# Eight cores, attention and expert layers in one kernel: x copied to the output in DRAM, projections added by accumulating transfers, and the first 512 tokens taken through alone

## The chip, the cores and the metric

One Trainium2 chip; the same program runs on all 8 of its cores, each on its own 2048 tokens. A core has TensorE (PE, matmuls; PEld is its weight load), VectorE (DVE), ScalarE (ACT), GpSimd (POOL) and SyncE (SP), each with its own in-order instruction stream, and 16 DMA engines. SP issues plain transfers on a hardware queue (q1 in the rows); POOL issues on a software queue (q0) the ones that cast, gather or accumulate. The metric is the device time of the slowest core in microseconds (us), the median over runs.

## The reference, cut to what matters

```python
xn = layernorm(x)                                   # (2048 tokens, 1024) a core
q, k, v = split(xn @ w_qkv.T + b_qkv)               # 16 heads of 64
attn = softmax(q @ k.T / 8)                         # windows of 256 queries, 512 keys around them
a = (attn @ v) @ w_proj.T + b_proj
logits = xn @ gate_w.T + gate_b                     # 8 experts
top_v, top_i = top_k(logits, 2); w = softmax(top_v)
h = (xn @ w0[e].T + b0[e]) * silu(xn @ w1[e].T + b1[e])
f = sum over the two chosen e of  w * (h @ w2[e].T + b2[e])
out = x + a + f
```

## The kernel before

A list written out by hand, `build_order`, sets one order of work items, and each engine's program walks it and does its part. Tokens come in 16 tiles of 128 (`ti`), four tiles to a chunk. Items: `LS` (statistics of a tile, DVE), `NW` (1/sigma for some tiles, DVE), `LN` (normalise a tile to bf16 `xnr`, ACT; SP then writes it to `xn_scratch` in DRAM for the expert stage), `XT` (eight PE transposes into `xnT`, emptied by ACT), `V` (half of a tile's values: eight 512-column matmuls L384, emptied by DVE L848), `QK c,p,0/1` (queries or keys of head pair p for a chunk: eight matmuls L400, emptied by DVE into `qr` or by ACT into `kr`), `LG`/`LT`/`RT1`..`RT3` (router), `OHB`/`OH`/`TAB` (one-hot matmuls and then the tables of token indices), `PROJ ti,h` (projection of half a tile, L448 and L452).

Attention runs over 64 units `u` (window u // 8, head pair u % 8). A unit is the scores `S` of the next unit, then its `fill[u]` items, then `AV u` (PE, then a reciprocal and a product on DVE). What is not attention sits in `fill` as work for PE between scores and values.

The residual: SP loads x tiles into four SBUF buffers `ob` (`load_res`), DVE adds each projection into its buffer (L961), and SP writes the buffer to `out`. Before it loads the next residual tile into a buffer, SP waits for the write of the old one, and it does these steps one after the other in its own order. DVE waits for the residual tile (`d_xres`) before it empties a `PROJ`.

POOL loads `wv` and `wqk` at the start; after `TAB` it issues three gathers of rows of `xn_scratch`, and then the first expert block's weights: three `wex<-wa` (2048 KB each in SBUF, cast from float32), three `wex<-wb` (1024 KB), `sa` (2048 KB), each held until attention has reached a unit (`s_av`), and `sb` (1024 KB), held until the writes out of `ob2` and `ob3` have landed, which lie in the same place. The expert stage is 39 blocks of 128 tokens. PE starts a block's first hidden matmuls (L561) when weights and bias seeds are there; ACT waits before its first `Silu` until all tiles of `ob` are written out, and then each block's results are added to `out` by an accumulating scatter (L1190). POOL issues a later block's weights (`rows`) as PE gets through the block before.

```python
            g.wait_ge(s_h0, 4 * b + 2)
            rows(wad[s1][0], wa_in[0], idx_k[(1, 0)], b, d_a[0])
```

Of the kernel before, what the change touches and what calls it, by code (L numbers as in the profile page):

```python
# [19 lines left out]
NW = 8  # L20
# [18 lines left out]


def build_order():
    o = [("LS", 0), ("NW", 0, 1), ("LN", 0), ("XT", 0), ("LS", 1), ("LS", 2), ("NW", 1, 2), ("V", 0, 0)]
    o += [("LN", 1), ("LN", 2), ("XT", 1), ("XT", 2), ("LS", 3), ("LS", 4), ("NW", 3, 2), ("LN", 3), ("LN", 4)]
    o += [("V", 1, 0), ("V", 2, 0), ("LS", 5), ("LS", 6), ("V", 0, 1), ("V", 1, 1), ("LS", 7), ("NW", 5, 3)]
    o += [("V", 2, 1), ("XT", 3), ("XT", 4), ("LN", 5), ("LN", 6), ("V", 3, 0), ("V", 4, 0), ("V", 3, 1), ("V", 4, 1)]
    o += [("XT", 5), ("LN", 7), ("XT", 6), ("V", 5, 0), ("XT", 7), ("V", 6, 0), ("V", 5, 1), ("V", 6, 1)]
    o += [("V", 7, 0), ("V", 7, 1), ("GS",)]
    for p in range(NP):
        o += [("QK", 0, p, 0), ("QK", 0, p, 1)]
    fill = {u: [] for u in range(64)}  # L50
    for p in range(8):
        fill[p].append(("LG", p))
        if p:
            fill[p].append(("LT", p - 1))
    for i in range(4):
        fill[2 * i + 1] += [("QK", 1, i, 0), ("QK", 1, i, 1)]
        fill[i] += [("LS", 8 + i)] + ([("NW", 8, 4)] if i == 3 else [])
        fill[3 + i] += [("LN", 8 + i)]
        fill[4 + i] += [("XT", 8 + i)]
# [3 lines left out]
    fill[8] = [("LT", 7)] + fill[8] + [("NW", 12, 4), ("RT1",), ("V", 8, 0)]  # L63
    fill[9] += [("RT2",), ("V", 8, 1), ("V", 9, 0)]
    fill[10] += [("V", 9, 1), ("RK",), ("GW", 0)]
    fill[11] += [("GW", 1), ("GW", 2), ("GW", 3), ("V", 10, 0)]
    fill[12] += [("V", 10, 1), ("V", 11, 0)]
    fill[13] += [("V", 11, 1)]
    fill[14] += [("PROJ", 0, 0), ("PROJ", 0, 1)]
    fill[15] += [("PROJ", 1, 0), ("PROJ", 1, 1)]  # L70
    for p in range(8):
        fill[16 + p] += [("QK", 2, p, 0), ("QK", 2, p, 1)]
        fill[32 + p] += [("QK", 3, p, 0), ("QK", 3, p, 1)]
    for i in range(9):
        fill[16 + min(i, 7)] += [("RT3", i)]
    for i in range(4):
        fill[18 + i] += [("LN", 12 + i)]
        fill[19 + i] += [("XT", 12 + i)]
    for i in range(8):
        fill[24 + i] += [("V", 12 + i // 2, i % 2)]  # L80
# [4 lines left out]
    fill[25] += [("OH", 0)]  # L85
    fill[26] += [("OHB", 1)]
    fill[28] += [("OH", 1)]
    fill[29] += [("OHB", 2)]
    fill[33] += [("OH", 2)]
    fill[34] += [("OHB", 3)]  # L90
    fill[36] += [("OH", 3)]
# [23 lines left out]
EARLY = GUSE[("GS",)]  # L115
# [5 lines left out]
def build_program():  # L121
# [67 lines left out]
    XSO = [64 * KB, 68 * KB, 160 * KB, 164 * KB] + [72 * KB + i * 4 * KB for i in range(4)]  # L189
# [148 lines left out]
    def gbank(it):  # L338
        return gb8[GBANK[GUSE[it]]]
# [270 lines left out]
    def dve_program(v):  # L610
# [201 lines left out]
        for it in ORDER:  # L812
# [288 lines left out]
    def sp_program(q):  # L1101
# [6 lines left out]
        def load_res(ti):  # L1108
            q.dma_start(out=ob[OBI[ti]][:], in_=x_in[ti * 128:(ti + 1) * 128, :]).then_inc(d_xres[OBI[ti]], 16)

        load_x(0)
        q.dma_start(out=cf[:], in_=cf_in[:]).then_inc(d_cf, 16)
        for ti in range(1, 3):
            load_x(ti)
        q.dma_start(out=bvb[:], in_=bv_in[None, :].partition_broadcast(128)).then_inc(d_bvb, 16)
        for ti in range(3, 8):
            load_x(ti)
        for it in ORDER:
            n = it[0]
            if n == "LN":  # L1120
                ti = it[1]
                q.wait_ge(s_ln, ti + 1)
                q.dma_start(out=xn_hbm[ti * 128:(ti + 1) * 128, :],
                            in_=xnr[nplace(ti)][:]).then_inc(d_xn8 if ti < 8 else d_xn[ti % 2], 16)
                if 8 <= ti < 12:
                    load_x(ti + 4)
            elif n == "V" and it[1:] == (6, 1):
                q.wait_ge(s_g, GUSE[it] + 1)
                load_xT(0)
                load_xT(1)  # L1130
            elif n == "QK" and it[1] == 0 and it[3] == 0 and it[2] >= 4:
                q.wait_ge(s_g, GUSE[it] + 1)
                load_x(it[2] + 4)
            elif n == "LG" and it[1] + 2 < 8:
                q.wait_ge(s_g, GUSE[it] + 1)
                load_xT(it[1] + 2)
            elif n == "RT1":
                load_res(0)
                load_res(1)
            elif n == "PROJ" and it[2] == 1:  # L1140
                ti = it[1]
                q.wait_ge(s_gd, GCNT[GUSE[it]])
                if ti == 2:
                    q.wait_ge(s_ln, NT)
                    load_res(4)
                    load_res(5)
                q.dma_start(out=out_hbm[ti * 128:(ti + 1) * 128, :], in_=ob[OBI[ti]][:]).then_inc(d_o[OBI[ti]], 16)
                nt = [j for j in range(ti + 1, NT) if OBI[j] == OBI[ti]][:1]
                for j in nt:
                    q.wait_ge(d_o[OBI[ti]], obcount(ti))  # L1150
                    load_res(j)
# [183 lines left out]
```

## Time and profile before

| what | value |
|---|---|
| median of 3 runs | 1428.49 us (1424.48 to 1429.18) |
| the profiled execution's own time | 1431.48 us |
| its span on the slowest core (core 3) | 1429.9 us (others from 1393.7) |
| PE busy | 1276.0 us, 89% of the span |
| DVE, ACT, POOL busy | 699.1, 458.8, 413.3 us |
| transfers on the software queue q0 | 139.89 MB, 57.7% of 16 engines |
| transfers on the hardware queue q1 | 38.98 MB, 8.4% of 16 engines |

How to read it: PE is busy most of the time, but the time is set stage by stage. The stages of core 3 are the first one (to 96.7 us, when the first scores start), attention (to about 450 us), the passage to the expert stage (first L561 at 481.7 us) and the 39 blocks.

### The profile page before, as it was taken

The numbers are of one execution on the slowest core, as the hardware profiler recorded it, in microseconds if no ns is written. First come the engines' busy times: TensorE is split into PE (matmuls) and PEld (weight loads), VectorE is DVE, ScalarE is ACT, GpSimd is POOL, SyncE is SP. The second block draws the span as 40 slices with busy tenths as digits, with TensorE's granted clock in tenths as the row PEclk, the third lists the DMA queues.
The fourth block names the chain that finished last, engine by engine and source line by source line (L and its number), as shares of the span: only waits on it lengthen the run. The fifth ranks groups of instructions, "written<-read, shape, count | busy, mean of one in ns | idle before, by whom it ended". The sixth has DMA issues, their size and how long they took to land.

```text
span 1429.9 us, 27538 instructions; the slowest of 8 cores (1393.7 to 1429.9 us)
## 1 busy us (share of the span) xinstructions
PE 1276.0 (89%) x7530; PEld 618.0 (43%) x7530; DVE 699.1 (49%) x3290; ACT 458.8 (32%) x624; POOL 413.3 (29%) x402
## 2 busy tenths in 40 slices
PE   2899899889986899899988899999898999899996
PEld 1444344444443444344444444444444444444442
DVE  4426667887675544344443334444344444344441
ACT  2323335533463123232322223232222232233232
POOL 1000000000100144343543344444344454444442
PEclk9999999999998999999999999999999999999998
DMA  9925602211499759797789878889999489823122
GB/s 215 192 90 187 162 1 75 89 45 46 105 180 194 183 100 182 133 183 122 134 141 168 142 121 141 148 142 162 178 164 176 83 165 177 140 37 46 23 31 45
DMA packets 65640, 180.64 MB, mean 126 GB/s; under 512 B 39319, under 2 KB 39447, under 8 KB 55392
## 3 DMA queue, kind: packets, MB, share of 16 engines
q0 software_dynamic: 54704, 139.89, 57.7%
q1 hardware_dynamic: 10800, 38.98, 8.4%
q8 instruction: 79, 1.29, 0.4%
q14 instruction: 57, 0.47, 0.1%
HBM read 1034.90 MB, written 33.03 MB: 747 GB/s over the span
## 4 chain that ended last, share of the span: by engine, by line
PE 55%; DMA 34%; DVE 5%; issue 3%; DVEq 1%; ACT 0%; POOL 0%; SPq 0%; POOLq 0%; ACTq 0%
PE ps L561 25%; DMA wex<-wa,idx_k 17%; PE psav L537 11%; DMA sa<-wa,idx_s 6%; PE psg L400 6%; DMA out<-ob 4%; DMA wex<-wb,idx_k 3%; PE psg L452 3%; PE psg L408 2%; PE psg L384 2%; DMA xs<-x 2%; PE psg L548 1%; PE ps L384 1%; DMA ob<-x 1%; PE ps L478 1%
## 5 line engine op out<-in xcount | busy, mean ns | idle before, releaser
L561 PE MATMUL ps<-wex,xTb 128*128 x1872 | 433.4, 386 | 30.3 <-DMA wex<-wa,idx_k 30.3
L987 DVE STREAM_SHUFFLE ps<-cb 128x128 f32<-128x128 f32 x1248 | 285.4, 291 | 3.9 <-issue 1.1
L561 PEld LDWEIGHTS ps<-wex,xTb 128*128 128x128 bf16 x1872 | 181.7, 99 | 233.0 <-issue 46.3
L987 DVE LOAD_MASK_SELECT ps<-cb x1248 | 17.3, 14 | 499.6 <-ACT sil L1090 483.3
L537 PE MATMUL psav<-wex,acT 128*128 x936 | 223.7, 382 | 13.9 <-DMA wex<-wb,idx_k 13.8
L1063 ACT ACTIVATE acT<-psg 128x512 bf16<-128x512 bf16 x156 | 92.8, 595 | 364.0 <-PE psg L548 364.0
L1177 POOL DMA_INDIRECT wex<-wa,idx_k x114 | 114.0, 1000 | 240.9 <-PE ps L561 221.8
L1050 ACT ACTIVATE exp<-ps,c_shift 128x1024 bf16<-128x1024 f32 (+1 forms) x128 | 128.7, 1057 | 121.2 <-PE ps L478 120.6
L1090 ACT ACTIVATE sil<-ps 128x512 bf16<-128x512 f32 x156 | 93.2, 597 | 221.2 <-PE ps L561 221.2
L561 PE MATMUL ps<-sa,xTb 128*128 128x512 bf16 x624 | 142.5, 382 | 12.0 <-DMA sa<-wa,idx_s 10.5
L1177 POOL DMA_INDIRECT wex<-wb,idx_k x114 | 113.0, 991 | 118.6 <-PE psav L537 105.3
L537 PEld LDWEIGHTS psav<-wex,acT 128*128 128x128 bf16 x936 | 90.5, 98 | 117.5 <-issue 18.4
L400 PE MATMUL psg<-xnT,wqk 128*128 128x512 bf16 x512 | 116.9, 383 | 5.7 <-DVE vr L848 3.9
L968 DVE RECIPROCAL rc<-psav 128x256 f32<-128x256 f32 x64 | 112.2, 1754 | 18.3 <-PE psav L506 17.5
L1009 DVE TENSOR_TENSOR act<-ps,sil 128x512 bf16<-128x512 f32 x156 | 107.7, 690 | 25.3 <-PE ps L561 10.9
L1182 POOL DMA_INDIRECT xr<-xn_scratch,tok_g x39 | 39.2, 1006 | 230.5 <-PE psg L400 220.2
L561 PEld LDWEIGHTS ps<-sa,xTb 128*128 128x128 bf16 x624 | 59.5, 98 | 78.6 <-issue 14.9
L400 PEld LDWEIGHTS psg<-xnT,wqk 128*128 128x128 bf16 x512 | 48.3, 98 | 66.0 <-issue 12.9
L537 PE MATMUL psav<-sb,acT 128*128 128x512 bf16 x312 | 73.7, 379 | 0.0
L1177 POOL DMA_INDIRECT sa<-wa,idx_s x38 | 37.6, 990 | 118.1 <-PE ps L561 109.0
L1190 POOL DMA_INDIRECT out<-yb,tok_s x39 | 62.9, 1612 | 19.3 <-issue 10.0
L548 PEld LDWEIGHTS psg<-id_bf,act 128*128 128x128 bf16 x624 | 48.5, 99 | 37.5 <-issue 1.7
(198 smaller groups left out, 1045.6 us busy)
## 6 DMA issues: line engine op xcount, KB each, us to landing
xs<-x SPq DMA_DIRECT2D x16, 512.0 KB, 6.0
xTc<-xTc SPq DMA_DIRECT2D x8, 1024.0 KB, 6.0
ob<-x SPq DMA_DIRECT2D x16, 512.0 KB, 4.4
out<-ob SPq DMA_DIRECT2D x16, 512.0 KB, 5.7
wex<-wa POOLq DMA_DIRECT2D x3, 2048.0 KB, 21.3
xn_scratch<-xnr SPq DMA_DIRECT2D x16, 256.0 KB, 8.6
wqk<-wqk POOLq DMA_DIRECT2D x4, 1024.0 KB, 26.5
wex<-wb POOLq DMA_DIRECT2D x3, 1024.0 KB, 37.2
```

Source lines behind the costliest of these rows:

```text
L400: m = t.matmul(ps[:], wqk[p][:, o:o + 128], xnT[c % 2][:, k * 512:(k + 1) * 512], start=k == 0, stop=k == 7)
L537: m = t.matmul(psav[h][:], acT[s % 3][:, j * 128:(j + 1) * 128], rhs, start=nn == 0 and j == 0, stop=nn == 3 and j == 3)
L548: m = t.transpose(psg[0][:].bitcast(BF16)[:, j * 128:(j + 1) * 128], act[s % 2][:, j * 128:(j + 1) * 128], id_bf[:])
L561: m = t.matmul(dst, xTb[b % 2][:, k * 128:(k + 1) * 128], rhs, start=False, stop=k == 7, skip_group_check=True)
L968: v.reciprocal(rc[u % 2][:], psav[u % 2][:, 256:512])
L987: m = v.stream_shuffle(bank[:, q * 128:(q + 1) * 128], cb[b % 2][:], [lane] * 32)
L1009: v.tensor_tensor(act[s % 2][:], ph0[s % 2], sil[s % 2][:], ALU.mult).then_inc(s_act, 1)
L1050: s.activation(out=e3, in_=p3, func=AF.Exp, bias=c_shift[:], scale=1.0 / 8.0).then_inc(s_exp, 1)
L1063: s.activation(out=acT[q % 3][:], in_=psg[0][:].bitcast(BF16)[:, 0:512], func=AF.Copy).then_inc(s_at, 1)
L1090: s.activation(out=sil[q % 2][:], in_=ph1[q % 2], func=AF.Silu).then_inc(s_sil, 1)
L1177: g.indirect_dma_start(out=out, out_offset=None, in_=table[:], in_offset=bass.IndirectOffsetOnAxis(ap=idx[:, b:b + 1], axis=0), bounds_che ...
L1190: g.indirect_dma_start(out=out_hbm[:], out_offset=bass.IndirectOffsetOnAxis(ap=tok_s[:, b:b + 1], axis=0), in_=yb[b % 2][:], in_offset=Non ...
```

## The change

Three things. First, the start: x tiles 0 to 3 are loaded first, the weight loads of `wv` and `wqk` wait for less, and tiles 4 to 7 are loaded only after the second normalised tile is written. Only tiles 0 to 3 have their `V` items ahead of `QK 0`; tiles 4 to 7 are normalised and transposed among the `QK 0` items, and all later `V` items move to later units. `OHB`, `OH` and `TAB` move later too. Second, `out` starts as a copy of x, written by eight DRAM-to-DRAM transfers of 1024 KB on SP's queue in units 8 to 22. Third, `load_res` and the plain writes go; DVE copies a projection into `ob` without adding, and POOL adds the buffer to `out` by an accumulating transfer (`add_out`), on the queue that carries the weights.

```diff
+    o += [("GS",), ("V", 0, 0), ("LN", 1), ("LN", 2), ("XT", 1), ("XT", 2), ("LN", 3), ("V", 1, 0), ("V", 2, 0)]
+    o += [("XT", 3), ("V", 3, 0), ("V", 0, 1), ("V", 1, 1), ("V", 2, 1), ("LS", 4), ("LS", 5), ("V", 3, 1)]
+    o += [("LS", 6), ("LS", 7), ("NW", 4, 4)]
+    late = {0: [("LN", 4), ("LN", 5)], 1: [("XT", 4), ("LN", 6)], 2: [("XT", 5), ("LN", 7)], 3: [("XT", 6)], 4: [("XT", 7)]}
...
-        o += [("QK", 0, p, 0), ("QK", 0, p, 1)]
+        o += [("QK", 0, p, 0), ("QK", 0, p, 1)] + late.get(p, [])
...
+    for u, ti, h in ((5, 4, 0), (6, 4, 1), (12, 7, 0), (13, 7, 1), (14, 8, 0), (15, 8, 1), (17, 9, 0), (19, 9, 1),
+                     (21, 10, 0), (23, 10, 1), (24, 11, 0), (25, 11, 1)):
+        fill[u] += [("V", ti, h)]
...
-        fill[24 + i] += [("V", 12 + i // 2, i % 2)]
+        fill[26 + i] += [("V", 12 + i // 2, i % 2)]
...
-    fill[37] += [("TAB",)]
+    fill[39] += [("TAB",)]
...
-                if c == 0 and p == 0:
-                    v.wait_ge(d_xn8, 16 * 8)
+                if c < 2 and p == 0:
+                    v.wait_ge(d_xe[c], 16 * 4)
...
-                v.wait_ge(d_xres[OBI[ti]], obcount(ti))
+                if obcount(ti) > 16:
+                    v.wait_ge(d_o[OBI[ti]], obcount(ti) - 16)
+                if ti in (4, 5):
+                    v.wait_ge(s_ln, NT)
...
-                v.tensor_tensor(o_[:, hs], o_[:, hs], gbank(it)[:], ALU.add).then_inc(s_gd, 1)
+                v.tensor_copy(o_[:, hs], gbank(it)[:]).then_inc(s_gd, 1)
...
+        def copy_x(i):
+            r = slice(i * 256, (i + 1) * 256)
+            q.dma_start(out=out_hbm[r, :], in_=x_in[r, :]).then_inc(d_cp[i], 16)
...
+                if ti == 1:
+                    for j in range(4, 8):
+                        load_x(j)
+                if ti == 7:
+                    load_xT(0)
+                    load_xT(1)
...
-        g.wait_ge(d_x[5], 16)
+        g.wait_ge(d_x[3], 16)
         g.dma_start(out=wv[1][:], in_=wv_in[128:256, :]).then_inc(d_wv[1], 16)
-        g.wait_ge(d_x[7], 16)
...
+        def add_out(ti):
+            g.wait_ge(s_gd, GCNT[GUSE[("PROJ", ti, 1)]])
+            g.wait_ge(d_cp[ti // 2], 16)
+            g.dma_start(out=out_hbm[ti * 128:(ti + 1) * 128, :], in_=ob[OBI[ti]][:],
+                        accum_op=ALU.add).then_inc(d_o[OBI[ti]], 16)
```

SP's queue at the start. Names: `xs` are the x tiles 0 to 7 (`xs_72` to `xs_79`), `xnr_105` to `xnr_108` the first normalised tiles, `bvb` the bias of v. Before:

```order
L1103 DMA xs_74<-x 128x1024
L1115 DMA bvb<-bv 128x1024
L1103 DMA xs_75<-x 128x1024
L1103 DMA xs_76<-x 128x1024
L1103 DMA xs_77<-x 128x1024
L1103 DMA xs_78<-x 128x1024
L1103 DMA xs_79<-x 128x1024
L1123 DMA xn_scratch<-xnr_105 128x1024 [waits s_ln]
L1123 DMA xn_scratch<-xnr_106 128x1024 [waits s_ln]
L1123 DMA xn_scratch<-xnr_107 128x1024 [waits s_ln]
L1123 DMA xn_scratch<-xnr_108 128x1024 [waits s_ln]
```

And of the change, the same place:

```order
L1106 DMA xs_75<-x 128x1024
L1119 DMA bvb<-bv 128x1024
L1125 DMA xn_scratch<-xnr_105 128x1024 [waits s_ln]
L1125 DMA xn_scratch<-xnr_106 128x1024 [waits s_ln]
L1106 DMA xs_76<-x 128x1024
L1106 DMA xs_77<-x 128x1024
L1106 DMA xs_78<-x 128x1024
L1106 DMA xs_79<-x 128x1024
L1125 DMA xn_scratch<-xnr_107 128x1024 [waits s_ln]
L1125 DMA xn_scratch<-xnr_108 128x1024 [waits s_ln]
```

The loads of x tiles 4 to 7 now stand between the writes of normalised tiles 1 and 2. DVE's first query item waits for the writes of tiles 0 to 3 (`d_xe0`); of the change, on DVE at the end of the first stage:

```order
L839 SCALAR_TENSOR_TENSOR rs<-nw 128x4
L841 SCALAR_TENSOR_TENSOR nb<-mv,rs 128x4
L858 TENSOR_SCALAR qr_82<-psg,cf 128x512 [waits d_xe0,s_g]
L858 TENSOR_SCALAR qr_82<-psg,cf 128x512 [waits s_g] x7
L862 COPY lgT_116<-psg 8x256 [waits s_g]
```

That wait was for the writes of all eight tiles before (`d_xn8`), and it stood behind all 16 `V` items of these tiles; now it stands behind eight. POOL's queue from the gathers to the expert stage, of the change (`out<-ob` are the accumulating transfers of tiles 7 to 15, `xr` the gathers):

```order
L1205 DMA wex<-wa 128x8192 [waits s_av]
L1189 DMA out<-ob_149 128x1024 [waits s_gd,d_cp4]
L1205 DMA wex<-wa 128x8192 [waits s_av]
L1210 DMA wex<-wb 128x4096 [waits s_av]
L1189 DMA out<-ob_150 128x1024 [waits s_gd,d_cp4]
L1210 DMA wex<-wb 128x4096 [waits s_av]
L1189 DMA out<-ob_147 128x1024 [waits s_gd,d_cp5]
L1210 DMA wex<-wb 128x4096 [waits s_av]
L1214 DMA sa_178<-wa 128x8192 [waits s_av]
L1189 DMA out<-ob_148 128x1024 [waits s_gd,d_cp5]
```

Before, the weights follow one another there with nothing between:

```order
L1205 DMA wex<-wa 128x8192 [waits s_av] x3
L1208 DMA wex<-wb 128x4096 [waits s_av] x3
L1210 DMA sa_178<-wa 128x8192 [waits s_av]
L1214 DMA sb_179<-wb 128x4096 [waits s_g,d_o2,d_o3]
L1177 DMA sa_178<-wa,idx_s 128x8192 [waits s_ao,s_h0]
```

In the change the additions of tiles 7 to 11 stand among these weights and those of tiles 12 to 15 follow tile 11's, ahead of `sb`.

## Rows read from the trace of the kernel before

**Rows 1.** The page: the span, and the chain that ended last, by engine

```profile
span 1429.9 us, 27538 instructions; the slowest of 8 cores (1393.7 to 1429.9 us)
PE 55%; DMA 34%; DVE 5%; issue 3%; DVEq 1%; ACT 0%; POOL 0%; SPq 0%; POOLq 0%; ACTq 0%
```

**Rows 2.** The chain, 390 to 506 us: start, length, what

```profile
392.46 29.05 DMA out<-ob
...
444.07 16.90 DMA ob<-x
...
481.68 7.08 PE ps L561 x32
...
489.52 15.48 DMA wex<-wa,idx_k
```

**Rows 3.** The chain at the end of the first stage: start, length, what

```profile
69.09 27.64 PE psg L400 x128
96.73 0.45 PE ps L478 x6
```

**Rows 4.** DMA queues, 16 to 22 us: packets, MB, share of 16 engines

```profile
q0 software_dynamic: 100, 0.82, 75.6%
q1 hardware_dynamic: 121, 0.44, 25.2%
```

**Rows 5.** DMA queues, 44 to 60 us, the same columns

```profile
q0 software_dynamic: 323, 2.28, 89.9%
q1 hardware_dynamic: 323, 0.60, 11.0%
```

**Rows 6.** Stretches of attention: from:to, length, busy of PE, PEld, DVE, ACT, POOL

```profile
137.70:153.60 15.90, 14.79 (x108) 7.23 (x107) 9.06 (x16) 8.33 (x10) 0.00 (x0) 1.00 0.64 221
176.90:185.30 8.40, 8.40 (x52) 3.91 (x51) 5.55 (x12) 2.19 (x3) 0.00 (x0) 0.89 0.00 0
203.50:208.60 5.10, 5.10 (x42) 2.59 (x40) 3.56 (x4) 2.12 (x3) 0.00 (x0) 1.00 0.01 3
212.00:236.00 24.00, 24.00 (x175) 11.38 (x174) 17.21 (x36) 9.84 (x11) 0.00 (x0) 1.00 0.26 89
243.30:284.50 41.20, 35.61 (x282) 18.27 (x283) 33.78 (x110) 23.30 (x24) 0.00 (x0) 1.00 0.27 80
284.50:329.00 44.50, 36.39 (x277) 18.27 (x276) 37.85 (x79) 14.21 (x14) 0.00 (x0) 0.92 0.14 52
329.00:342.00 13.00, 13.00 (x98) 6.68 (x97) 6.89 (x8) 5.58 (x7) 0.00 (x0) 1.00 0.13 43
97.00:381.00 284.00, 256.29 (x1856) 124.98 (x1852) 196.83 (x430) 118.09 (x126) 4.08 (x5) 0.98 0.27 82
```

**Rows 7.** DVE in order of time: start, length, line, operation [idle before it, releaser]

```profile
366.74 0.20 DVE L941 SCALAR_TENSOR_TENSOR rt<-tls 128x39 f32<-128x39 f32 x1
...
368.32 0.20 DVE L953 TENSOR_TENSOR tok_s<-rt,rt 128x39 int32<-128x39 f32 x1
...
378.29 0.69 DVE L961 TENSOR_TENSOR ob<-ob,psg 128x512 f32<-128x512 f32 x1 [3.12 <-PE psg L452]
...
461.13 0.69 DVE L961 TENSOR_TENSOR ob<-ob,psg 128x512 f32<-128x512 f32 x1 [13.10 <-DMA ob<-x]
```

**Rows 8.** POOL's issues in order of time, the same columns

```profile
376.95 1.09 POOL L1182 DMA_INDIRECT xr<-xn_scratch,tok_g  x1 [220.23 <-PE psg L400]
...
480.77 0.53 POOL L1214 DMA_DIRECT2D sb<-wb  x1 [59.03 <-DMA out<-ob]
```

**Rows 9.** DMA queues, 384 to 464 us: packets, MB, share

```profile
q0 software_dynamic: 1076, 11.76, 88.0%
q1 hardware_dynamic: 848, 3.09, 11.6%
```

**Rows 10.** DMA queue, 1420 to 1424 us: one accumulating scatter of 128 rows, alone

```profile
q0 software_dynamic: 144, 0.52, 86.6%
```

**Rows 11.** DMA queue, 472 to 480 us: plain writes of `ob`, alone

```profile
q1 hardware_dynamic: 543, 2.01, 92.5%
```

More of the change, by code:

```diff
@@ L41, in build_order @@
 def build_order():
[L42 to L47, printed above, removed]
+    o = [("LS", 0), ("NW", 0, 1), ("LN", 0), ("XT", 0), ("LS", 1), ("LS", 2), ("NW", 1, 2), ("LS", 3), ("NW", 3, 1)]
+    o += [("GS",), ("V", 0, 0), ("LN", 1), ("LN", 2), ("XT", 1), ("XT", 2), ("LN", 3), ("V", 1, 0), ("V", 2, 0)]
+    o += [("XT", 3), ("V", 3, 0), ("V", 0, 1), ("V", 1, 1), ("V", 2, 1), ("LS", 4), ("LS", 5), ("V", 3, 1)]
+    o += [("LS", 6), ("LS", 7), ("NW", 4, 4)]
+    late = {0: [("LN", 4), ("LN", 5)], 1: [("XT", 4), ("LN", 6)], 2: [("XT", 5), ("LN", 7)], 3: [("XT", 6)], 4: [("XT", 7)]}
     for p in range(NP):
-        o += [("QK", 0, p, 0), ("QK", 0, p, 1)]
+        o += [("QK", 0, p, 0), ("QK", 0, p, 1)] + late.get(p, [])
     fill = {u: [] for u in range(64)}
@@ L62, in build_order @@
         fill[8 + i] += [("QK", 1, 4 + i, 0), ("QK", 1, 4 + i, 1)]
[L63 to L68, printed above, removed]
+    fill[8] = [("LT", 7)] + fill[8] + [("NW", 12, 4), ("RT1",), ("V", 5, 0)]
+    fill[9] += [("RT2",), ("V", 5, 1)]
+    fill[10] += [("V", 6, 0), ("RK",), ("GW", 0)]
+    fill[11] += [("GW", 1), ("GW", 2), ("GW", 3), ("V", 6, 1)]
+    for u, ti, h in ((5, 4, 0), (6, 4, 1), (12, 7, 0), (13, 7, 1), (14, 8, 0), (15, 8, 1), (17, 9, 0), (19, 9, 1),
+                     (21, 10, 0), (23, 10, 1), (24, 11, 0), (25, 11, 1)):
+        fill[u] += [("V", ti, h)]
     fill[14] += [("PROJ", 0, 0), ("PROJ", 0, 1)]
@@ L84, in build_order @@
     fill[24] += [("OHB", 0)]
[L85 to L91, printed above, removed]
-    fill[37] += [("TAB",)]
+    fill[27] += [("OH", 0)]
+    fill[28] += [("OHB", 1)]
+    fill[31] += [("OH", 1)]
+    fill[32] += [("OHB", 2)]
+    fill[35] += [("OH", 2)]
+    fill[36] += [("OHB", 3)]
+    fill[38] += [("OH", 3)]
+    fill[39] += [("TAB",)]
     fill[62] += [("BX",)]
@@ L113 @@
         GEV.append("A" if on_act else "D")
-EARLY = GUSE[("GS",)]
+EARLY = GUSE[("QK", 0, 0, 0)]
 GBANK = [i % 8 if i < EARLY else i % 2 for i in range(len(GEV))]
@@ L188, in build_program @@
     xnT = [sb(f"xnT{i}", [128, 8 * 512], BF16, 48 * KB + i * 8 * KB) for i in range(2)]
-    XSO = [64 * KB, 68 * KB, 160 * KB, 164 * KB] + [72 * KB + i * 4 * KB for i in range(4)]
+    XSO = [64 * KB, 68 * KB, 160 * KB, 164 * KB] + [112 * KB + i * 4 * KB for i in range(4)]
     xs = [sb(f"xs{i}", [128, D], F32, XSO[i]) for i in range(8)]
@@ L278, in build_program @@
     d_x = [sem(f"d_x{i}") for i in range(8)]
-    d_xn8 = sem("d_xn8")
+    d_xe = [sem(f"d_xe{i}") for i in range(2)]
     d_xn = [sem(f"d_xn{i}") for i in range(2)]
     d_xT = [sem(f"d_xT{i}") for i in range(2)]
-    d_xres = [sem(f"d_xres{i}") for i in range(4)]
+    d_cp = [sem(f"d_cp{i}") for i in range(8)]
     d_o = [sem(f"d_o{i}") for i in range(4)]
@@ L1106, in load_xT @@
             q.dma_start(out=xTc[j % 2][:], in_=xTc_in[j * 128:(j + 1) * 128, :]).then_inc(d_xT[j % 2], 16)
-        def load_res(ti):
-            q.dma_start(out=ob[OBI[ti]][:], in_=x_in[ti * 128:(ti + 1) * 128, :]).then_inc(d_xres[OBI[ti]], 16)
+        def copy_x(i):
+            r = slice(i * 256, (i + 1) * 256)
+            q.dma_start(out=out_hbm[r, :], in_=x_in[r, :]).then_inc(d_cp[i], 16)
         load_x(0)
         q.dma_start(out=cf[:], in_=cf_in[:]).then_inc(d_cf, 16)
-        for ti in range(1, 3):
+        for ti in range(1, 4):
             load_x(ti)
         q.dma_start(out=bvb[:], in_=bv_in[None, :].partition_broadcast(128)).then_inc(d_bvb, 16)
-        for ti in range(3, 8):
-            load_x(ti)
         for it in ORDER:
@@ L1123, in sp_program @@
                 q.dma_start(out=xn_hbm[ti * 128:(ti + 1) * 128, :],
-                            in_=xnr[nplace(ti)][:]).then_inc(d_xn8 if ti < 8 else d_xn[ti % 2], 16)
+                            in_=xnr[nplace(ti)][:]).then_inc(d_xe[ti // 4] if ti < 8 else d_xn[ti % 2], 16)
+                if ti == 1:
[4 more added lines that the diff above has]
+                    load_xT(1)
                 if 8 <= ti < 12:
                     load_x(ti + 4)
[L1127 to L1130, printed above, removed]
             elif n == "QK" and it[1] == 0 and it[3] == 0 and it[2] >= 4:
@@ L1136, in sp_program @@
                 load_xT(it[1] + 2)
[L1137 to L1151, printed above, removed]
+            elif n == "QK" and it[3] == 1 and ((it[1] == 1 and it[2] >= 4) or (it[1] == 2 and it[2] % 2 == 0)):
+                q.wait_ge(s_g, GUSE[it] + 1)
+                copy_x(it[2] - 4 if it[1] == 1 else 4 + it[2] // 2)
             elif n == "TAB":
@@ L1192, in scatter @@
                                  compute_op=ALU.add).then_inc(d_sc, 16)
+        def add_out(ti):
[3 more added lines that the diff above has]
+                        accum_op=ALU.add).then_inc(d_o[OBI[ti]], 16)
+        for ti in range(7):
+            add_out(ti)
         g.wait_ge(s_tab, 1)
-        g.wait_ge(d_xn8, 16 * 8)
+        for i in range(2):
+            g.wait_ge(d_xe[i], 16 * 4)
         g.wait_ge(d_xn[0], 16 * 4)
@@ L1205, in pool_program @@
             g.dma_start(out=wad[0][i], in_=wa_in[i][0:128, :]).then_inc(d_a[i], 16)
+            if i < 2:
+                add_out(7 + i)
         for i, u in ((0, 47), (2, 49), (3, 51)):
@@ L1208, in pool_program @@
             g.dma_start(out=wbd[0][i], in_=wb_in[i][0:128, :]).then_inc(d_b[i], 16)
+            if i != 3:
+                add_out(9 if i == 0 else 10)
         g.wait_ge(s_av, 53)
         g.dma_start(out=sa0[:], in_=wa0_in[0:128, :]).then_inc(d_a0, 16)
+        for ti in range(11, NT):
+            add_out(ti)
         g.wait_ge(s_g, len(GEV))
```

## The prediction

> **What bounds the kernel now.** I read the page first: its chain is 55% PE and 34% DMA [rows 1], so transfers hold PE up in places. Of that chain in order of time I read two stretches, because the change touches both. In the passage to the expert stage it does not run over PE at all for 70 us: a write of a residual buffer takes 29.05 us, a second write follows, then a load of 16.90 us [rows 2], and DVE stands idle for 13.10 us until that load is in [rows 7]. The expert matmuls start at 481.68 us; what holds PE next is the load of the second block's first weights, which lands at 505.0 us [rows 2]. In the first stage PE runs the 16 groups of `QK 0` without a break, 27.64 us, and the first scores start at 96.73 us [rows 3].
>
> So there are two places for a gain: the first 97 us, and the residual tiles around 450 us. The second needs a closer look, since the residual's removal only helps as far as the weights are there. For that I read the queues, POOL's issues, and attention cut into stretches of units.
>
> **First stage, the loads.** The weights of this stage are six transfers of 1.05 MB on the software queue. While they run, the hardware queue moves 121 packets in 6 us [rows 4] and 323 in 16 us [rows 5]: 20.2 packets a us both times, although the first are rows of x and the second the half as large rows of `xn`. Packets take turns, so a transfer of 128 rows, counted as 144 packets [rows 10], takes 7.1 us there whatever its bytes. The weights themselves get 2.28 MB in 16 us, 0.143 MB a us, so all six need 44 us. From some 16 us on they no longer pause in the changed kernel, since the second and the later ones wait only for x tile 3: they end near 60 us. In SP's queue of the change eight transfers have to pass before DVE may empty the first query group: two writes, four x tiles, two writes. In 44 us 889 packets pass, that is 6.2 transfers; the other 1.8 (260 packets) go when the weights are through, at 543 packets in 8 us [rows 11], in 3.8 us. So `d_xe0` comes at about 64 us. Until then PE can do `V` of four tiles and two query groups and then has no free bank. Behind it 14 groups at 27.64/16 = 1.73 us, four transposes at about 0.5 us and the emptying of one bank give 64 + 0.7 + 24.2 + 2 = 91 us, with a restart after a pause 92: **5 us earlier** than 96.7. Bounds: if that wait did not hold, the first `wqk` would be in at 16 + 3 x 7.4 = 38 us, and scores could start at 68, 29 us earlier; if the weights ran at the pace of [rows 5] only from 20 us on, nothing is gained.
>
> **First stage, the work put off.** Eight `V` items (1.73 us of PE each, the same eight matmuls as a query group) leave the time before the scores and come back in attention. Stretch by stretch [rows 6]: units 5 and 6 (137.7 to 153.6) take two and have 1.1 us idle, +2.4. Units 9 and 12 (176.9 and 203.5) each lose one, and PE is full there, -3.5. Units 14, 15 and 17 (212 to 236) take three, full, +5.2. Units 19, 21 and 23 (243.3 to 284.5) take three, with 5.6 us of PE idle and DVE nearly as full, +1.6. Units 24 to 31 (284.5 to 329) have as many as before and one `OHB` fewer on DVE; PE idles 8.1 us there, I take -2.5. Units 32 and 33 (329 to 342) take two, full, +3.5. Sum **+6.7**. Bounds: 0, if the 27.7 us that PE idles in all of attention up to 381 us hides them; 13.9, if none is hidden.
>
> **The tables.** `TAB` moves behind the last projection of unit 39. DVE's `TAB` ran from 366.74 to 368.5, and POOL's gathers started at 376.95, released by the last query group and not by it [rows 7, 8]. Now it starts after the emptying that ended at 378.98 and takes 1.9 us; with the same kind of latency the gathers start at about 381.5: **+4.6**. Nothing covers it, since all weights queue behind the gathers.
>
> So the gathers, and with them the weight queue, start at -5 + 6.7 + 4.6 = +6.3 us against before.
>
> **The passage.** Before, 128.1 us lie between the first gather (376.95) and the landing at 505.0. Seven weight loads take about 80 us of it: 11.76 MB, 88.0% of the engines, the hardware queue takes 11.6% [rows 9]. Served alone they need 70.4 us. Then the queue waits: `sb` is issued only at 480.77, held for 59.03 us by the writes of `ob` [rows 8]. In the change that hold ends earlier, but nine accumulating transfers (tiles 7 to 15) stand in the same queue ahead of `sb`. One such addition of 0.52 MB took 86.6% of 4 us, 3.5 us [rows 10]; a plain write takes 92.5% of 8 us over 2.01 MB, 1.9 us [rows 11]. That is the lower bound, and 5 us (a half more than the row) my upper one; between full transfers the row's start-up is partly hidden, I take 3.2. The sum of the queue: 7 us for the gathers (the weights begin at 384), 70.4, nine times 3.2 = 28.8, then `sb`, a gather and 2 MB of rows, 3.4 MB at 0.167 MB a us = 20.4, and 2 for the last landing: 128.6 us. The same as before, **+0.5**: the residual stall goes, and the queue takes its place. PE is not the later of the two: without the 13.10 us of stall it would be ready earlier, and DVE now waits for the addition of tile 11 before it empties tile 15's projection (`d_o`), then ACT for tile 15's before the first `Silu`.
>
> The Trainium skill has a rule that speaks for a shorter passage: "DMA: Bandwidth & Descriptors", section "Anatomy of one DMA — SWDGE (gpsimd) path", puts one transfer at about 2.0 us plus its bytes over 436e3. By it the seven loads would be an estimated 40 us and not 70. The trace disagrees for these casting loads: 11.76 MB at 88.0% of 80 us is 167 GB/s.
>
> **Hidden parts.** The copies of x run in units 8 to 22, where DMA is 27% busy on the mean (97 to 381 us, [rows 6]); they are first needed when tile 0 is added. If they were not in time, DVE and PE would wait from the third projection on, by the pace of [rows 11] some 4 us a copy. The emptying of a projection by a copy instead of an addition (0.69 us, [rows 7]) I take as equal.
>
> **Sum.** +6.3 + 0.5 = +7 on 1431.48: 1438. The median of the runs lies 3.0 under the profiled execution, so I predict 1435.
>
> **Rivals.**
> 1. The start is really shorter: the hardware queue gets a half of the engines, tile 7 and the last writes are in by about 43 us, scores start near 70. Then -26 + 6.7 + 4.6 + 0.5 = -14, **1414**. It decides once `d_xe0` comes before about 57 us. Against it: shares of 25.2% and 11.0% [rows 4, 5]. Chance 0.13.
> 2. The put-off `V` items are hidden in PE's idle time: -5 + 0 + 4.6 + 0.5 = 0, **1428**, no change. For it: 27.7 us of idle; against: the full stretches of [rows 6]. Chance 0.25.
> 3. Additions among the weights cost 5 us each: nine times 1.8 = +16 more, **1451**. For it: each reads its rows of `out` before it writes them. Chance 0.12.
> 4. The weight queue does not bind. Then attention's end sets the start of the expert stage: without 13.10 us of stall and 1.7 us later by the first stage and its put-off work, -11, **1417**. Against it: 70.4 us of loads [rows 9]. Chance 0.05. The Trainium skill's rule quoted above would have it so.
>
> **How the numbers follow.** The forecast keeps 0.45; its own range is 1430 to 1443. A change of 0.3%, 4.3 us, is about what a measurement of this kernel can tell from none. Faster: rivals 1 and 4 and a fifth of rival 2, 0.23. Same (1424.2 to 1432.8): most of rival 2 and 0.10 of the forecast, 0.27. Slower: the rest, 0.50. The range from 1417 to 1447 leaves out about half of rivals 1 and 3.
>
> **What would show it.** In the profile after: DVE's first L858 at about 64 us, released by a transfer of `xn_scratch`, with PE idle before it; scores at 92; units 14 to 17 and 32, 33 longer by 1.7 us an item; the gathers released by DVE's table near 383; no 13 us stall of DVE at the projection of tile 13, but one at tile 15 on `out<-ob`; first L561 within a few us of before, the first `Silu` released by `out<-ob`; the second block's weights landing near 512. I am wrong if scores start before 85, if additions take under 2.5 or over 4 us in the queue, or if attention takes its eight items for nothing.

## The result, and the profile after

The changed kernel takes 1456.48 us (median of 10 runs, the kernel before 1432.9 on the same chip): the ratio is **1.0175, 95% interval 1.0146 to 1.0204**. It is slower by some 25 us. That is outside the range of the prediction, 1417 to 1447; 1435 was forecast. The medians also hold runs in which the cores of a die were slower, at a lower granted clock, and the ratios leave these out. The profiled execution took 1462.95 us, span 1461.4.

The page after shows the span, and the chain that ended last, by engine (before: [rows 1]):

```profile
span 1461.4 us, 27537 instructions; the slowest of 8 cores (1422.5 to 1461.4 us)
...
PE 58%; DMA 28%; DVE 5%; issue 4%; DVEq 2%; another core or an unknown queue 1%; ACT 1%; SPq 0%; POOL 0%; ACTq 0%; POOLq 0%
```

Transfers have lost share of the chain (34% to 28%) and PE has gained (55% to 58%), in a span that is 31.5 us longer. So the question is which PE work came onto the path.

**The first stage.** PE in order of time (start, length, line, operation [idle before it, releaser]), to be held against [rows 3]:

```profile
42.84 3.62 PE L400 MATMUL psg<-xnT,wqk 128*128 128x512 bf16 x16
68.76 5.62 PE L400 MATMUL psg<-xnT,wqk 128*128 128x512 bf16 x16 [22.30 <-DVE qr L858]
74.22 0.61 PE L374 MATMUL psg<-id_bf,xnr 128*128 128x128 bf16 x8
75.41 3.61 PE L400 MATMUL psg<-xnT,wqk 128*128 128x512 bf16 x16 [0.59 <-ACT kr L1041]
78.86 0.61 PE L374 MATMUL psg<-id_bf,xnr 128*128 128x128 bf16 x8
80.10 3.61 PE L400 MATMUL psg<-xnT,wqk 128*128 128x512 bf16 x16 [0.62 <-ACT kr L1041]
...
89.55 10.52 PE L400 MATMUL psg<-xnT,wqk 128*128 128x512 bf16 x48 [0.74 <-ACT kr L1041]
100.01 0.50 PE L478 MATMUL ps<-qr,kr 64*128 64x256 bf16 x6
```

PE stands for 22.30 us after the first two query groups and is released by DVE's first emptying (L858). The scores begin at 100.01 us; before, at 96.73. From one pair of groups to the next it takes 4.7 us while a transpose stands between them, since two banks are all there is: the first group behind a transpose needs the bank of the key group ahead of it, and PE waits 0.59 to 0.74 us until ACT has emptied that (L1041). Three pairs without a transpose take 10.52 us together. DVE in the same stretch:

```profile
61.01 1.28 DVE L818 BATCH_NORM_STATS2 st<-xs 128x6 f32<-128x512 f32 x2 [7.27 <-DMA xs<-x]
...
63.22 1.29 DVE L818 BATCH_NORM_STATS2 st<-xs 128x6 f32<-128x512 f32 x2 [0.64 <-DMA xs<-x]
...
67.67 0.75 DVE L858 TENSOR_SCALAR qr<-psg,cf 128x512 bf16<-128x512 f32 x1
```

What DVE waits for is x tile 7: it lands at 63.1 us, and its statistics end at 67.6. The `xn` rows, `d_xe0`, come at 64.4 us and hold nothing any more.

**Attention.** The same units as in [rows 6], seven stretches, and a last one, units 34 to 39 (from:to, length, busy of PE, PEld, DVE, ACT, POOL, granted clock, DMA share, GB/s):

```profile
141.10:160.60 19.50, 18.39 (x125) 8.76 (x123) 10.33 (x18) 9.57 (x11) 0.00 (x0) 1.00 0.72 215
183.70:190.30 6.60, 6.60 (x44) 3.10 (x43) 4.81 (x10) 2.14 (x3) 0.00 (x0) 0.86 0.65 159
208.40:211.80 3.40, 3.40 (x34) 1.80 (x32) 2.88 (x3) 2.15 (x3) 0.00 (x0) 1.00 0.00 0
215.20:244.60 29.40, 29.40 (x198) 13.54 (x197) 19.31 (x40) 9.84 (x11) 1.78 (x2) 1.00 0.42 72
251.50:297.50 46.00, 41.23 (x308) 20.54 (x307) 35.70 (x113) 23.19 (x24) 1.69 (x2) 1.00 0.42 93
297.50:339.20 41.70, 36.60 (x277) 18.14 (x276) 33.94 (x63) 14.22 (x14) 1.69 (x2) 0.92 0.22 28
339.20:358.10 18.90, 15.90 (x106) 7.45 (x105) 11.94 (x25) 5.56 (x7) 0.00 (x0) 1.00 0.13 25
358.10:399.40 41.30, 38.80 (x302) 19.75 (x299) 25.71 (x48) 18.34 (x20) 1.60 (x2) 1.00 0.09 14
```

Against before the first seven give +3.6, -1.8, -1.7, +5.4, +4.8, -2.8 and +5.9: +13.4, where +6.7 was forecast; units 34 to 39 take 2.2 us more (39.1 before), with one `OH` more among them. In units 19 to 23 PE's idle time went from 5.6 to 4.8 us only: the three items cost 4.8 us there, not 1.6.

**The passage.** POOL's issues (before: [rows 8]) and the chain (before: [rows 2]):

```profile
398.63 1.11 POOL L1173 DMA_INDIRECT xr<-xn_scratch,tok_g  x1 [28.87 <-issue]
...
505.55 0.85 POOL L1189 DMA_DIRECT2D out<-ob  x1 [21.72 <-DVE ob L964]
509.02 0.56 POOL L1220 DMA_DIRECT2D sb<-wb  x1 [2.61 <-DMA out<-ob]
```

```profile
482.39 21.11 another core or an unknown queue
...
505.55 7.89 DMA out<-ob
...
514.97 0.61 ACT sil L1093
```

What the chain gives to an unknown queue is, by DVE's own row for tile 15's projection, a wait for an accumulating transfer:

```profile
503.66 1.29 DVE L964 COPY ob<-psg 128x512 f32<-128x512 f32 x2 [21.27 <-DMA out<-ob]
```

The gathers start at 398.63 us instead of 376.95. The stall at tile 13's projection is gone; one of 21 us at tile 15's has come, as forecast (6.8 to 21.3 us over the eight cores), and the first `Silu` waits for the last addition.

**One table for all that follows.** From each profile, means over the eight cores in us: first scores; end of unit 0 (DVE's last operation for it); from there to the end of unit 39; from there to the first gather; first gather; from there to the end. The last column is the ratio to the kernel before with its 95% interval. Each row is one execution; the two of the changed kernel show how far one differs from the next, about 1 us up to the gathers and 7.5 us behind them.

| kernel | scores | unit 0 | to unit 39 | to gather | gather | gather to end | ratio |
|---|---|---|---|---|---|---|---|
| before | 95.4 | 107.0 | 272.3 | -4.9 | 374.5 | 1037.1 | |
| changed | 98.7 | 111.4 | 287.1 | -1.2 | 397.3 | 1042.0 | 1.0175 (1.0146-1.0204) |
| changed, again | 99.6 | 111.7 | 287.8 | -1.2 | 398.3 | 1034.5 | 1.0188 (1.0111-1.0265) |
| order alone | 99.4 | 111.9 | 287.3 | -1.2 | 398.0 | 1036.9 | none |
| additions alone | 93.9 | 106.0 | 272.1 | -4.9 | 373.3 | 1035.1 | 0.9994 (0.9944-1.0043) |
| x first | 86.6 | 99.3 | 287.0 | -1.2 | 385.1 | 1036.6 | 1.0067 (1.0031-1.0102) |
| V late | 95.7 | 106.7 | 287.5 | -1.3 | 392.9 | 1035.1 | 1.0101 (1.0055-1.0146) |
| tables back | 99.1 | 111.6 | 285.0 | -4.8 | 391.8 | 1036.6 | 1.0121 (1.0071-1.0171) |
| early weights | 94.2 | 105.6 | 272.4 | -5.0 | 373.1 | 1028.4 | 0.9952 (0.9911-0.9993) |
| statistics early | 78.2 | 90.3 | 287.2 | -1.2 | 376.3 | 1036.3 | 1.0009 (0.9955-1.0062) |
| all together | 78.2 | 90.3 | 285.2 | -4.7 | 370.8 | 1031.7 | 0.9952 (0.9919-0.9985) |
| product later | 76.8 | 88.7 | 283.2 | -5.1 | 366.8 | 1025.1 | 0.9928 (0.9887-0.9969) |

The changed kernel reaches the gathers 22.8 us late: 4.4 up to the end of unit 0, 14.8 in units 1 to 39, 3.7 from there to the gathers. The two columns between unit 0 and the gathers agree within 0.8 us among kernels that share an order there, so differences of 2 us in them can be read; differences of a few us in the column behind the gathers cannot.

### The profile page after: what moved, and what is told of

Read it like the earlier page. It is cut to its first block, busy times and chain, and to the rows that moved or that the text cites. A ratio compares the mean times of both kernels' runs of the same rounds, so it can differ in the third digit from the quotient of the medians.

```text
span 1461.4 us, 27537 instructions; the slowest of 8 cores (1422.5 to 1461.4 us)
## 1 busy us (share of the span) xinstructions
PE 1278.7 (87%) x7530; PEld 619.5 (42%) x7530; DVE 700.3 (48%) x3290; ACT 458.5 (31%) x624; POOL 426.9 (29%) x418
## 4 chain that ended last, share of the span: by engine, by line
PE 58%; DMA 28%; DVE 5%; issue 4%; DVEq 2%; another core or an unknown queue 1%; ACT 1%; SPq 0%; POOL 0%; ACTq 0%; POOLq 0%
PE ps L561 25%; DMA wex<-wa,idx_k 15%; PE psav L537 11%; PE psg L400 6%; DMA sa<-wa,idx_s 5%; DMA wex<-wb,idx_k 4%; PE psg L452 3%; DMA xs<-x 3%; PE psg L384 3%; PE psg L408 2%; PE ps L478 2%; PE psav L501 1%; PE psg L548 1%; PE psav L506 1%
## 5 line engine op out<-in xcount | busy, mean ns | idle before, releaser
L400 PE MATMUL psg<-xnT,wqk 128*128 128x512 bf16 x512 | 120.0, 388 | 31.2 <-DVE qr L858 22.3
L971 DVE RECIPROCAL rc<-psav 128x256 f32<-128x256 f32 x64 | 112.2, 1754 | 16.5 <-PE psav L506 15.4
L561 PEld LDWEIGHTS ps<-sa,xTb 128*128 128x128 bf16 x624 | 60.1, 99 | 98.7 <-issue 36.4
L1189 POOL DMA_DIRECT2D out<-ob x16 | 13.9, 868 | 284.4 <-DVE ob L964 196.0
```

What stands on the lines that cost most here:

```text
L400: m = t.matmul(ps[:], wqk[p][:, o:o + 128], xnT[c % 2][:, k * 512:(k + 1) * 512], start=k == 0, stop=k == 7)
L561: m = t.matmul(dst, xTb[b % 2][:, k * 128:(k + 1) * 128], rhs, start=False, stop=k == 7, skip_group_check=True)
```

## The experiments

My theory was that the start, the put-off items and the accumulating transfers all cost something; the main rival, that one of them alone (above all the transfers) explains the loss. The first four kernels split the change.

**The order alone**: of the changed kernel, only the residual is put back.

```diff
-                v.tensor_copy(o_[:, hs], gbank(it)[:]).then_inc(s_gd, 1)
+                v.tensor_tensor(o_[:, hs], o_[:, hs], gbank(it)[:], ALU.add).then_inc(s_gd, 1)
...
-        for ti in range(7):
-            add_out(ti)
```

> The changed order of the first stage, of the V items, of the one-hot sums and of the tables, but the residual rows loaded, added by DVE and written as in the kernel before. Theory (the order costs the most: 3.3 us at the start, some 13.5 us for the put-off V items, some 4.6 us for the tables, and the accumulating transfers only about 5): first scores near 100 us, gathers near 396 us, 128 us from the first gather to the second block's first weights as before, median about 1450. Rival (the accumulating transfers cost all of it): gathers late too, but the time is given back in the passage, about 1432.

1454.16 and 1455.24 us in the two runs that count, too few for an interval. Gathers at 398.0, and from there to the end 1036.9 as before. The order alone gives the whole loss up to the gathers, and with the residual rows nothing is given back behind them. The rival falls.

**The additions alone**: the order of before, and the copy of x with accumulating transfers.

```diff
-                q.dma_start(out=out_hbm[ti * 128:(ti + 1) * 128, :], in_=ob[OBI[ti]][:]).then_inc(d_o[OBI[ti]], 16)
...
+        for ti in range(7):
+            add_out(ti)
```

> The order of the kernel before, with only the copy of x to the output and the accumulating transfers in place of the residual rows. Theory: first scores 97 us, gathers 377 us, and the passage to the second block's first weights 133 us instead of 128, so about 1436. The step as I forecast it: +0.5, about 1432. Rival (the accumulating transfers cost all of it): 150 us in the passage, about 1452.

No difference: 0.9994. So the rival, 20 us for the transfers, falls. My own theory, 5 us, the interval alone would not exclude, but the profiles speak against it: from the gathers to the end the three orders with residual rows take 1035.1 to 1037.1 us, mean 1036.4, and the six executions with accumulating transfers and late weights 1034.5 to 1042.0, mean 1036.9. DMA queue of this kernel from 384 to 464 us (packets, MB, share of the engines), for [rows 9]:

```profile
q0 software_dynamic: 1890, 13.19, 100.6%
```

The queue of the weights is full without a break, with 1.43 MB more in 80 us: the additions fill what the hardware queue's packets and the pauses had left. The expert matmuls start at 473.2 us (mean) instead of 480.2, since DVE no longer waits for residual rows. But the end gains only 2 us on the gathers, no more than one execution differs from the next: the blocks behind wait for their weights, as the early-weights kernel below shows.

**x first**: rows of x ahead of the weights.

```diff
+        for ti in range(4, 8):
+            load_x(ti)
...
-                if ti == 1:
-                    for j in range(4, 8):
-                        load_x(j)
...
-        g.wait_ge(d_x[3], 16)
+        g.wait_ge(d_x[5], 16)
...
+        g.wait_ge(d_x[7], 16)
```

> The changed kernel with one thing moved: x tiles 4 to 7 are loaded right behind the first four, and the weights wait for x tiles 5 and 7 as in the kernel before, so that rows of x no longer take turns with the weights. Theory (those rows and the writes of xn behind them crawl, and DVE waits for the last x tile ahead of the first query group): xn rows 0 to 3 in by about 50 us, query groups paced by the weights, first scores near 77 us instead of 100, the rest moved by as much, about 1434. Rival (the later weights cost as much as the earlier x gives, or the gain is lost in attention): scores near 95, or about 1455.

Scores at 86.6 instead of 98.7, and all of it is kept up to the gathers (12.2). So 12 us of the start hang on the order of x and weights on the queues. The queues of the changed kernel from 44 to 58 us, where x tiles 5 and 6 crawl:

```profile
q0 software_dynamic: 246, 1.82, 79.4%
q1 hardware_dynamic: 244, 0.91, 22.9%
```

246 packets of weights, 244 of x: one turn each, so the rows of x, half as large, got half the bytes. The Trainium skill has this rule ("DMA: Bandwidth & Descriptors", section "Queues, rings and completion order"): each DMA engine goes round the queues that have work, a packet at a time. These counts agree. The 77 us that I expected were not reached: PE still waits 5.91 us at its second pair,

```profile
55.67 5.14 PE L400 MATMUL psg<-xnT,wqk 128*128 128x512 bf16 x16 [5.91 <-DVE qr L858]
```

for the statistics of tiles 4 to 7, which stand on DVE ahead of the first emptying. That is taken up below.

**V late**: the kernel before, with the V items, one-hot sums and tables where the change has them.

```diff
-    o += [("V", 2, 1), ("XT", 3), ("XT", 4), ("LN", 5), ("LN", 6), ("V", 3, 0), ("V", 4, 0), ("V", 3, 1), ("V", 4, 1)]
-    o += [("XT", 5), ("LN", 7), ("XT", 6), ("V", 5, 0), ("XT", 7), ("V", 6, 0), ("V", 5, 1), ("V", 6, 1)]
-    o += [("V", 7, 0), ("V", 7, 1), ("GS",)]
+    o += [("V", 2, 1), ("XT", 3), ("XT", 4), ("LN", 5), ("LN", 6), ("V", 3, 0), ("V", 3, 1)]
+    o += [("XT", 5), ("LN", 7), ("XT", 6), ("XT", 7), ("GS",)]
```

> The kernel before with V of tiles 4 to 15, the one-hot sums and the tables put where the change has them, and nothing else of it. Theory (the put-off items cost nearly their full PE time, and in the first stage they had lain beside the wait for the xn rows): first scores still 94 to 97 us, gathers near 394 us, about 1446. As I forecast the items (+6.7, and +4.6 for the tables): gathers near 387, about 1439. Rival (the items are hidden): gathers near 380, about 1433.

As the theory had it. Eight V items fewer before the scores, and the scores start no earlier (95.7 against 95.4):

```profile
57.17 5.30 PE L400 MATMUL psg<-xnT,wqk 128*128 128x512 bf16 x16
71.02 26.04 PE L400 MATMUL psg<-xnT,wqk 128*128 128x512 bf16 x112 [8.55 <-DVE qr L858]
```

In their place PE waits for DVE's first emptying, and that for the `xn` rows:

```profile
70.02 0.75 DVE L858 TENSOR_SCALAR qr<-psg,cf 128x512 bf16<-128x512 f32 x1 [12.44 <-DMA xn_scratch<-xnr]
```

In the kernel before the items had lain beside this wait and cost nothing. In attention they cost 15.2 us with the sums (287.5 against 272.3).

**Tables back**: the changed kernel with the one-hot sums and `TAB` in their old units.

```diff
-    fill[27] += [("OH", 0)]
-    fill[28] += [("OHB", 1)]
+    fill[25] += [("OH", 0)]
+    fill[26] += [("OHB", 1)]
...
-    fill[39] += [("TAB",)]
+    fill[37] += [("TAB",)]
```

> The changed kernel with the one-hot sums and the tables back in the units of the kernel before; the V items stay where the change puts them. Theory (eight V items at their full 1.73 us make 13.8 us of attention, the moved one-hot sums little, the tables 3.7 us between the end of unit 39 and the gathers): from the output of unit 0 to that of unit 39 285 to 287 us as in the changed kernel, gathers 4 to 5 us earlier, about 1452. Rival (the one-hot sums moved onto the put-off items cost half of the 15 us): 280 us from unit 0 to 39, gathers some 11 us earlier, about 1445.

285.0 us from unit 0 to 39, gathers 5.5 to 6.5 us earlier: of the 14.8 us the V items make 12.7; the moved sums, and `TAB` on DVE in unit 39, make 2.1 and another 3.6 behind that unit. The rival (half for the sums) falls.

**Statistics early**: x first, and DVE's `LS` and `NW` of tiles 4 to 7 moved into its waits.

```diff
-    o += [("GS",), ("V", 0, 0), ("LN", 1), ("LN", 2), ("XT", 1), ("XT", 2), ("LN", 3), ("V", 1, 0), ("V", 2, 0)]
-    o += [("XT", 3), ("V", 3, 0), ("V", 0, 1), ("V", 1, 1), ("V", 2, 1), ("LS", 4), ("LS", 5), ("V", 3, 1)]
-    o += [("LS", 6), ("LS", 7), ("NW", 4, 4)]
+    o += [("GS",), ("LS", 4), ("LS", 5), ("V", 0, 0), ("LN", 1), ("LN", 2), ("XT", 1), ("XT", 2), ("LN", 3)]
+    o += [("LS", 6), ("V", 1, 0), ("V", 2, 0), ("LS", 7), ("XT", 3), ("V", 3, 0), ("V", 0, 1), ("V", 1, 1), ("V", 2, 1)]
+    o += [("NW", 4, 4), ("V", 3, 1)]
```

> As the kernel with x loaded ahead of the weights, but DVE's statistics of x tiles 4 to 7 moved ahead into its waits, so that they no longer stand before the first query group. Theory (of the start of that kernel 5.9 us are this wait of PE, and behind it the query groups are paced by the weights): first scores near 80 instead of 86.6 us, the rest moved by as much, about 1433. Rival (the weights pace the groups anyway): 86 us, about 1439.

```profile
46.24 7.07 PE L400 MATMUL psg<-xnT,wqk 128*128 128x512 bf16 x32 [0.96 <-DMA wqk<-wqk]
53.14 0.61 PE L374 MATMUL psg<-id_bf,xnr 128*128 128x128 bf16 x8
54.34 3.61 PE L400 MATMUL psg<-xnT,wqk 128*128 128x512 bf16 x16 [0.59 <-ACT kr L1041]
...
78.93 0.50 PE L478 MATMUL ps<-qr,kr 64*128 64x256 bf16 x6
```

Between the first two pairs PE no longer waits for DVE, and scores start at 78.2 us (mean), 20.5 earlier than in the changed kernel. The start is now 17 us shorter than before, the V items, sums and tables take it all back, and the time is that of before (1.0009).

**The changed kernel again**, since its first profile had 5 us more behind the gathers than the order alone.

> The changed kernel unaltered, on the chip of these runs. From its first trace: gathers 23 us later than before, from the gathers to the end 1042 us against 1037 before and 1037 in the kernel with the changed order alone. Theory (the additions cost 5 us in the passage of the changed kernel): 1042 again. Rival (the 5 us belong to that one execution): 1037, and a time near that of the order alone, about 1454.

1034.5 us from the gathers to the end: the 5 us belonged to that one execution, and my theory of them falls. The ratio is the same, 1.0188.

**Early weights**: the additions alone, and four of the seven weight loads ahead of the gathers.

```diff
+        g.wait_ge(s_g, GUSE[("QK", 2, 7, 1)] + 1)
+        g.dma_start(out=wbd[0][0], in_=wb_in[0][0:128, :]).then_inc(d_b[0], 16)
+        g.dma_start(out=wbd[0][2], in_=wb_in[2][0:128, :]).then_inc(d_b[2], 16)
...
+        g.wait_ge(s_g, GUSE[("V", 15, 1)] + 1)
+        g.dma_start(out=wad[0][2], in_=wa_in[2][0:128, :]).then_inc(d_a[2], 16)
...
+        g.wait_ge(s_g, GUSE[("QK", 3, 3, 1)] + 1)
+        g.dma_start(out=wad[0][0], in_=wa_in[0][0:128, :]).then_inc(d_a[0], 16)
```

> The kernel with the order of before and the accumulating transfers, in which four of the seven weight loads of the first expert block go ahead of the gathers, as soon as their places are free (after the last query group of the third chunk, after V of tile 15, after the fourth pair of the last chunk). Theory (the passage is bounded by the weights in their queue, and the additions cost nothing that shows because the removed residual rows gave as much): first expert matmuls within 3 us of the last projection, some 8 us earlier than 473, the loads of the second block as much earlier, about 1419. Rival (the end of the expert stage hangs on the queue of all later blocks and gives nothing back, or PE is the later of the two already): 1427, no change.

0.9952 against 0.9994 without it; the two intervals overlap, so the times alone do not show a gain. The profiles do: expert matmuls at 466.3 us instead of 473.2, and from the first gather to there 93 to 94 us in all three kernels with early weights, 100 to 106 in all others. From the gathers to the end these three take 1025.1 to 1031.7 us, and no profile without early weights less than 1034.5. So the queue did bound the passage, and the gain is a microsecond short of the 8 expected; in the chain only the second block's loads are left, on core 3 landing at 488.2 where before it was 505.0 [rows 2]:

```profile
462.51 7.08 PE ps L561 x32
...
470.35 17.87 DMA wex<-wa,idx_k
```

**All together**: early statistics, tables back, early weights, on the changed kernel.

> The changed kernel with everything that the runs so far point to: x ahead of the weights, DVE's statistics of tiles 4 to 7 ahead of the first query group, the one-hot sums and tables in their old units, and four of the seven weight loads ahead of the gathers. Theory (the costs add: first scores 17 us earlier than before, eight V items 12.7 us later, tables at no loss, the loads -7): gathers near 370, first expert matmuls near 463, end 10 us under the kernel before, about 1421. Rival (the accumulating transfers or the late V items cost more as soon as the loads leave the path): 1428 or more.

Gathers at 370.8, experts at 464.8, 0.9952: faster than before, though by 7 us and not 10. The gathers are 3.7 us earlier than before, as expected; the 3.3 us that are missing behind them (1031.7 to the end, against 1028.4 with the early weights on the old order) are less than the two executions of the changed kernel differ by, so no cause is to be sought for them.

**The product later**: the same, with one product a unit later.

```diff
-    fill[25] += [("OH", 0)]
-    fill[26] += [("OHB", 1)]
+    fill[26] += [("OH", 0), ("OHB", 1)]
```

> As the kernel with everything, but the first one-hot product waits one unit longer, so that PE does not stand before it (4.8 us of idle before that product in the kernel before). Theory (PE's idle time there is a wait for DVE's sums, which a later place takes away): units 23 to 31 3 to 4 us shorter, gathers near 367, about 1418. Rival (the wait only goes to the next sum or to DVE): no difference from the kernel with everything.

2.0 us from unit 0 to 39, less than the 3 to 4 expected, and 0.9928: **the lowest ratio of all, faster than both kernels**. In time it can't be told from the kernel with everything, whose interval overlaps. PE's idle time before that product was a wait on DVE (4.78 us in the kernel with everything); a part of it went to other items:

```profile
283.45 3.57 PE L383 MATMUL psg<-wv,xnT 128*128 128x512 bf16 x8 [3.25 <-DVE vr L847]
286.82 1.51 PE L435 MATMUL psg<-ohb,oha 128*128 128x195 bf16 x8
```

## Why the prediction was wrong, point by point

- **First stage, the loads: -5 forecast, +3.3 measured; the step failed.** Its first part held: `d_xe0` at about 64 us, read 64.4. The step then let the groups run from there. Two things were missing, 3.7 us and 2.8 us, and a third was too small by 1 us; together they are 7.5 of the 8 us between the forecast 92 and 100.01. DVE does not come to its emptying then: x tile 7 lands at 63.1 us behind the same crawl, and 4.5 us of statistics follow it, to 67.67. I had counted the x tiles as packets ahead of the writes, not as what DVE works on ahead of the wait. And 14 groups at 1.73 us and four transposes at 0.5 us were summed as PE time, while each pair with a transpose takes 4.7 us, 1.2 us more than its matmuls: besides the transpose some 0.7 us, four times, of waiting for a bank. The restart cost 2 us, not 1: the first pair after the pause takes 5.62 instead of 3.61 us, at a granted clock of 0.50, the lower of the two levels, until some 4 us after its start (from:to, length, busy times as above, then the granted clock):

```profile
68.70:70.70 2.00, 1.94 (x5) 0.72 (x6) 0.00 (x0) 1.42 (x2) 0.00 (x0) 0.50 0.35 131
70.70:72.70 2.00, 2.00 (x6) 0.73 (x5) 0.26 (x1) 0.00 (x0) 0.00 (x0) 0.50 0.35 131
72.70:74.40 1.70, 1.70 (x12) 0.77 (x11) 0.49 (x1) 0.00 (x0) 0.00 (x0) 0.96 0.00 0
```

  The kernel with the statistics early shows that the crawl and the statistics were real: without them the scores start at 78.2, though the pairs with a transpose still take 4.7 us.
- **The work put off: +6.7 forecast, 12.7 measured, and 2.1 with them for sums and tables up to unit 39; the step failed in its size.** The step credited idle PE time to the items ("with 5.6 us of PE idle", "PE idles 8.1 us there, I take -2.5"). PE's idle time from unit 0 to unit 39 is 25.9 us before (272.10 less 246.18) and 25.6 after (287.10 less 261.49), while its busy time grew by 15.3:

```profile
112.30:399.40 287.10, 261.49 (x1872) 127.00 (x1870) 198.88 (x433) 114.31 (x120) 7.33 (x9) 0.98 0.40 87
```

```profile
109.00:381.10 272.10, 246.18 (x1800) 120.95 (x1798) 193.27 (x425) 112.70 (x119) 4.18 (x5) 0.98 0.27 81
```

  (the changed kernel first, then the kernel before, core 3). With the tables back, so with the items alone, PE idles 24.6 us there (284.00 less 259.40). So of 25.9 us about 1 was used: in all three kernels nearly every gap ends with DVE or ACT (the longest one before, 4.8 us, with DVE, ahead of the first one-hot product), and the items went beside these waits and not into them. Why each item missed them was not tried one by one. Eight items at 1.73 us are 13.8 us, and 12.7 were paid: the upper bound of the step, 13.9, was nearly the right value.
- **The tables: +4.6 forecast, 3.7 measured.** Right in kind and nearly in size.
- **The passage: +0.5 forecast.** Additions alone: 2.0 us less from the gathers to the end, a ratio of no difference. The kind was right: the stall at tile 13 went, the queue took its place (100.6%), and DVE waits at tile 15. The sum behind it was right in part by luck: in the changed kernel, at the end of the queue, on core 3, three additions landed at 506.0, 508.5 and 511.0 us, 2.5 us each where I took 3.2. By that nine of them make 6 us less than I summed, and yet with the additions alone the stretch from the first gather to the second block's first weights is 125 and 132 us on the two cores for which the trace holds that landing, around the 128.6 forecast. Which other term was too small stays open.
- **Hidden copies and the emptying by a copy: nothing, as forecast.** Additions alone take 272.1 us from unit 0 to unit 39, the kernel before 272.3.
- **The rivals.** The first (start really shorter) did not come; its point of decision, `d_xe0` before 57 us, was not reached. The second (items hidden) is refuted by the idle time above. The third gave 1451, near the time that was measured, by a mechanism that did not happen: the additions cost nothing that the runs show. That it came near is luck. The fourth is refuted: the queue did bind, since relieving it brought the expert matmuls 6.9 us forward.

The gathers were forecast 6.3 us late and were 22.8 late. Of these 16.5 us, 8.3 are the start's up to the scores and 8.1 those from unit 0 to unit 39 (14.8 against 6.7); what is left, 1.1 in unit 0 and -0.9 for the tables, nearly cancels.

## What to carry to other kernels

Before work is moved off a stage, ask what it lies beside: here eight items had been covered by a wait for transfers, so moving them gained nothing there and cost their full time where they went. Idle time of an engine in a summed stretch was no room for more work here (about 1 us of 25.9 was used): look at what ends each gap, and count an item at its full time unless it is known to go into a gap. And what passes a queue one by one may hold the inputs of the engine that waits, so look for the last of all its inputs, and for the work that it still has to do on them.

## What the runs showed that I had not expected

Four loads of x ahead of the weights moved the first scores by 12 us, and the last weight load of the stage came only 3.5 us later for it (65.7 against 62.2 us on core 3). And accumulating transfers of 0.52 MB landed 2.5 us apart where others stood behind them in the queue; the accumulating scatter of the same size, from which I had priced them, took 3.5 us alone [rows 10].
